# Image rows in tiles of 128 with the first norm inside the stage, and layer 1's values weighed with the attention as weights, on residual tiles by batch pair

## The edit

The first stage takes the image in five tiles of 128 patch rows (the last has 64, and the 16 class tokens stand under them). The text is loaded straight into SBUF. Both are normalised for layer 0 and turned into `xT` in this stage, and the pass that read everything back and normalised it falls out; the residual rows are loaded during layer 0's attention. The patch gain and offset are applied by ScalarE, the projection's bias by a matmul with a row of ones. From layer 0's experts on, the residual lies in 24 tiles by pairs of sequences: the first 128 tokens of each, and a third tile with both remainders of 37 rows, at partitions 0 and 64. In layer 1's attention the attention is the stationary operand and the values move, so the output has tokens on the partitions and is added to `h` from PSUM. The turn back and its copy fall out. Loads and stores of these tiles take four DMAs a group.

```diff
-PT, NPT = 2 * NPATCH, B // 2
 KP = PATCH // 128
+NI = -(-B * NPATCH // 128)
+IMAGE_ROWS = [min(128, B * NPATCH - 128 * j) for j in range(NI)]
+IMAGE_ALL = IMAGE_ROWS[:-1] + [64 + B]
+NG = 4
+TEXT_UNIT = (0, 1, 2, 4, 6, 8, 10, 11)
+IMAGE_UNIT = (3, 5, 7, 9, 12)
...
+class PairRows:
+    rows, count = 128, 3 * (B // 2)
+    load_groups = norm_groups = (range(0, 6), range(6, 12), range(12, 18), range(18, 21), range(21, 24))
...
+    @staticmethod
+    def parts(tile_rows, token_rows, tiles):
+        p0, p1 = tiles.start // 3, tiles.stop // 3
+        inside = tile_rows.rearrange("r (p k) d -> r p k d", k=3)[:, p0:p1]
+        tokens = token_rows.rearrange("(p b s) d -> s p b d", b=2, s=SEQ)[:, p0:p1]
+        for b in range(2):
+            yield inside[:, :, b], tokens[0:MAIN, :, b]
+            yield inside[64 * b:64 * b + REM, :, 2], tokens[MAIN:SEQ, :, b]
...
+                patches(0)
...
+                patches(1)
                 sp.dma_start(w[:], d["tok_w"].rearrange("(c p) n -> p c n", p=128)).then_inc(w_in, 16)
...
+                patches(2)
+                patches(3)
+                patches(4)
...
+                sp.dma_start(h0_b[:, 1 + NPATCH:, :], d["txt"]).then_inc(tok_out, 16)
+                sp.dma_start(m.h0[TOK:TOK + SLOT], d["txt"][0]).then_inc(m.spare_out, 16)
+                for j in range(NI):
+                    sp.wait_ge(placed, j + 1)
+                    for b, first, at, n in image_pieces(j):
+                        sp.dma_start(h0_b[b, 1 + first:1 + first + n, :], tok[at:at + n, j, :]).then_inc(tok_out, 16)
                 sp.wait_ge(cls_done, 1)
...
+                sp.dma_start(h0_b[:, 0, :], tok[64:64 + B, NI - 1, :]).then_inc(tok_out, 16)
+                sp.wait_ge(tok_out, 16 * (2 + sum(len(image_pieces(j)) for j in range(NI))))
...
+                def project(j):
+                    n = IMAGE_ROWS[j]
+                    if j >= 2:
+                        pe.wait_ge(scaled, j - 1)
+                    pe.matmul(ps[0:n, YB + j % 2, 0:D], ones[:, 0:n], bias[:], start=True, stop=False)
+                    pe.wait_ge(xT_ready, j + 1)
+                    for k in range(KP):
+                        last = pe.matmul(ps[0:n, YB + j % 2, 0:D], xT[:, j % 2, k, 0:n], w[:, k, :],
+                                         start=False, stop=(k == KP - 1))
+                    last.then_inc(y_ready, 1)
...
+                def turn_image(j):
+                    u, n = IMAGE_UNIT[j], IMAGE_ALL[j]
+                    pe.wait_ge(image_ready, j + 1)
+                    pe.wait_ge(unit_kept, u - 1)
+                    for c in range(DK):
+                        last = pe.transpose(ps[:, UB + u % 2, c * 128:c * 128 + n], image[0:n, j % 2, c * 128:(c + 1) * 128],
+                                            m.ident[0:n, 0:n])
+                    last.then_inc(unit_ps, 1)
+                pe.wait_ge(small_in, 48)
...
+                def text_scale(q):
+                    act.wait_ge(shift_done, 2 * q // per + 1)
+                    for b in (2 * q, 2 * q + 1):
+                        act.activation(text[:, b, :], text[:, b, :], ACT.Identity, bias=shift[:, b:b + 1], scale=rt[:, b:b + 1])\
+                           .then_inc(text_ready, 1)
...
+                def keep_text(q):
+                    u = TEXT_UNIT[q]
+                    act.wait_ge(unit_ps, u + 1)
+                    pair = m.xT[:, :, q * PAIR:(q + 1) * PAIR].rearrange("p c (b t) -> p b c t", b=2)
+                    act.copy(pair[:, :, :, 1 + NPATCH:], ps[:, UB + u % 2, :].rearrange("p (b c t) -> p b c t", b=2, c=DK))\
+                       .then_inc(unit_kept, 1)
...
+                    whole = [(b, at) for b, first, at, n in image_pieces(j) if n == NPATCH]
+                    b0, a0 = whole[0]
+                    for b, first, at, n in image_pieces(j):
+                        if n < NPATCH:
+                            act.copy(by_batch[:, :, b, 1 + first:1 + first + n], turned[:, :, at:at + n])
+                    if j == NI - 1:
+                        act.copy(by_batch[:, :, :, 0], turned[:, :, 64:64 + B])
+                    act.copy(by_batch[:, :, b0:b0 + len(whole), 1:1 + NPATCH],
+                             turned[:, :, a0:a0 + len(whole) * NPATCH].rearrange("p c (b t) -> p c b t", b=len(whole)))\
+                       .then_inc(unit_kept, 1)
...
+                text_deviation(0)
+                gain(2)
+                token_deviation(0)
+                text_scale(0)
+                text_scale(1)
+                patch_deviation(3)
+                keep_text(0)
+                keep_text(1)
+                text_deviation(1)
+                image_deviation(0)
...
+                def place(j):
+                    n, every = IMAGE_ROWS[j], IMAGE_ALL[j]
+                    dve.wait_ge(mv2_done, j + 1)
+                    dve.scalar_tensor_tensor(tok[0:n, j, :], ps[0:n, YB + j % 2, 0:D], mv2[0:n, j, 0:1], rows[0:n, 0, :],
+                                             ALU.subtract, ALU.mult).then_inc(scaled, 1)
+                    dve.wait_ge(std2_done, j + 1)
+                    dve.reciprocal(r2[0:n, j:j + 1], std2[0:n, j:j + 1]).then_inc(r2_done, 1)
+                    dve.wait_ge(r2_done, j + 1)
+                    dve.wait_ge(scaled, j + 1)
+                    dve.scalar_tensor_tensor(tok[0:n, j, :], tok[0:n, j, :], r2[0:n, j:j + 1], pos[0:n, j, :],
+                                             ALU.mult, ALU.add).then_inc(placed, 1)
+                    dve.wait_ge(placed, j + 1)
+                    dve.bn_stats(st0[0:every, j, :], tok[0:every, j, :]).then_inc(st0_done, 1)
+                    dve.wait_ge(st0_done, j + 1)
+                    dve.bn_aggr(mv0[0:every, j, :], st0[0:every, j, :]).then_inc(mv0_done, 1)
+                def image_norm(j):
+                    n = IMAGE_ALL[j]
+                    dve.wait_ge(std0_done, j + 1)
+                    dve.reciprocal(r0[0:n, j:j + 1], std0[0:n, j:j + 1]).then_inc(r0_done, 1)
+                    dve.wait_ge(r0_done, j + 1)
+                    if j >= 2:
+                        dve.wait_ge(unit_ps, IMAGE_UNIT[j - 2] + 1)
+                    dve.tensor_scalar(image[0:n, j % 2, :], tok[0:n, j, :], mv0[0:n, j, 0:1], r0[0:n, j:j + 1],
...
+                h_t = m.h0[0:TOK].rearrange("(t p) d -> p t d", p=TP)
+                for g, ts in enumerate(GROUPS):
+                    sp.dma_start(m.h[0:TP, ts.start:ts.stop], h_t[:, ts.start:ts.stop]).then_inc(m.h_in[g], 16)
...
-        sp.dma_start(out.rearrange("(t p) d -> p t d", p=TP), m.h[:]).then_inc(m.rows_out, 16)
-        for tiles in GROUPS:
+        for rows, tokens in PairRows.parts(m.h[:], out, range(0, PairRows.count)):
+            sp.dma_start(tokens, rows).then_inc(m.rows_out, 16)
+        for tiles in PairRows.load_groups:
             wait_scaled(sp, tiles.stop - 1)
-            sp.dma_start(m.xrows.rearrange("(t p) d -> p t d", p=TP)[:, tiles.start:tiles.stop, 0:D],
-                         m.xn[:, tiles.start:tiles.stop]).then_inc(m.rows_out, 16)
+            for rows, tokens in PairRows.parts(m.xn[:], m.xrows[:, 0:D], tiles):
+                sp.dma_start(tokens, rows).then_inc(m.rows_out, 16)
...
                     m.attn_want = 16 * len(m.attn_loads)
                     tokenise(nc, sem, m, d)
-                with nc.sbuf_tensor("xn_0", [TP, NT, D], F32) as m.xn:
-                    normalise(nc, sem, m, "_0", shared=True)
                 attend0(nc, sem, m)
...
-                h_t = m.h0[0:TOK].rearrange("(t p) d -> p t d", p=TP)
-                for g, ts in enumerate(GROUPS):
-                    sp.dma_start(m.h[:, ts.start:ts.stop], h_t[:, ts.start:ts.stop]).then_inc(m.h_in[g], 16)
+                sp.wait_ge(h_blank, 2)
+                for g, tiles in enumerate(PairRows.load_groups):
+                    for rows, tokens in PairRows.parts(m.h[:], m.h0[0:TOK], tiles):
+                        sp.dma_start(rows, tokens).then_inc(m.h_in[g], 16)
...
                 def weigh_values(p):
+                    n, bank = p % 2, OB + 2 * (p % 2)
                     pe.wait_ge(attn, p + 1)
                     if p >= 2:
-                        pe.wait_ge(o_sb, p - 1)
+                        pe.wait_ge(added, p - 1)
                     for b in range(2):
-                        bank = OB + 2 * (p % 2) + b
+                        pe.matmul(ps[:, bank, b * D:(b + 1) * D], at[:, n, b * SEQ:b * SEQ + MAIN], v[:, p, b, :],
+                                  start=True, stop=True)
+                    for b in range(2):
+                        pe.matmul(ps[64 * b:64 * b + 64, bank + 1, 0:D], at[:, n, b * SEQ + MAIN:b * SEQ + MAIN + 64],
+                                  v[:, p, b, :], start=True, stop=False, skip_group_check=True)
+                    for b in range(2):
                         rows = slice(64 * b, 64 * b + REM)
-                        for c in range(DK):
```

(297 more changed lines are left out.)

256 lines of the change are left out of this document (115 added, 141 removed).

## The program it belongs to

```python
def _layernorm(x, axis=-1, eps=1e-05):
    m = jnp.mean(x, axis=axis, keepdims=True)
    v = jnp.var(x, axis=axis, keepdims=True)
    return (x - m) / jnp.sqrt(v + eps)
...
def _L0_tok_ref(img, cls_token, cls_pos_embedding, ln1_g, ln1_b, W, bias, ln2_g, ln2_b):
    ...
    x = layernorm(x, ln1_g, ln1_b)
    x = jnp.einsum('bhwp,pd->bhwd', x, W) + bias
    x = layernorm(x, ln2_g, ln2_b)
    pe = posemb_sincos_2d(HP, HP, DIM, x.dtype)
    x = x.reshape(b, HP * HP, DIM) + pe[None]
    ...
    return jnp.concatenate((cls_tokens, x), axis=1)
...
def _L1_attn_ref(x, Wqk, bqk, gamma, beta, Wv, bv, rel_emb):
    ...
    qk = jax.nn.swish(jnp.einsum('bsd,de->bse', x, Wqk) + bqk)
    q = qk * gamma[0] + beta[0]
    k = qk * gamma[1] + beta[1]
    v = jax.nn.swish(jnp.einsum('bsd,de->bse', x, Wv) + bv)
    sim = jnp.einsum('bid,bjd->bij', q, k) * scale
    sim = sim + bias
    attn = laplacian_attn_fn(sim)
    attn = jnp.where(future, 0.0, attn)
    return jnp.einsum('bij,bjd->bid', attn, v)
...
h = _L0_tok_ref(x, ...)
h = jnp.concatenate([h, txt], axis=1)
h = h + _L0_attn_ref(_layernorm(h, axis=-1), ...)
h = h + _L0_ffn_ref(_layernorm(h, axis=-1), ...)
h = h + _L1_attn_ref(_layernorm(h, axis=-1), ...)
h = h + _L1_ffn_ref(_layernorm(h, axis=-1), ...)
```

## The kernel as it stood

| what | before |
|---|---|
| median of 3 runs | 1082.11 us (1077.55 to 1082.85) |
| profiled execution, and its span | 1082.38 us, 1080.6 us |
| TensorE matmul busy | 896.3 us (83%) |
| VectorE busy | 696.5 us (64%) |
| ScalarE busy | 566.8 us (52%) |
| GpSimd busy | 247.1 us (23%) |
| mean DMA rate | 91 GB/s |
| granted TensorE clock, 50 to 60, 60 to 80 us | 0.72, 0.50 of full |
| granted TensorE clock, 720 to 750 us | 0.50 of full |

### Its profile

The page is one execution under the profiler, slowest core; times in us unless marked ns, Lnnn a source line. Parts: engine busy times, 40 slices in busy tenths (PEclk is TensorE's granted clock), DMA queues, the critical chain, the costliest instruction groups (busy, mean ns, idle before and its releaser), DMA issues. The chain is left out here.

```text
span 1080.6 us, 19145 instructions
## 1 busy us (share of the span) xinstructions
PE 896.3 (83%) x6262; PEld 759.2 (70%) x6263; DVE 696.5 (64%) x1651; ACT 566.8 (52%) x1440; POOL 247.1 (23%) x246
## 2 busy tenths in 40 slices
PE   2848999999998863999999955979882259999996
PEld 2527888888887752788888843857581149999885
DVE  4656888888888644676677625465347846776672
ACT  0055988998898441556656515321151146655562
POOL 1401011101100002233333310054102044445522
PEclk9957999999999865999999985965555569999998
DMA  8229000000000363466556534400071026545521
GB/s 253 61 62 312 2 0 1 0 0 0 0 0 1 96 157 137 148 184 192 168 174 194 151 53 100 165 1 0 1 200 51 1 66 165 144 117 127 123 25 20
DMA packets 69181, 98.55 MB, mean 91 GB/s; under 512 B 12530, under 2 KB 56706, under 8 KB 68834
## 3 DMA queue, kind: packets, MB, share of 16 engines
q1 hardware_dynamic: 57618, 82.13, 25.4%
q0 software_dynamic: 11520, 15.88, 8.3%
HBM read 78.35 MB, written 21.87 MB: 93 GB/s over the span
## 5 line engine op out<-in xcount | busy, mean ns | idle before, releaser
L719 ACT ACTIVATE probs<-psum,neg_max 128x165 f32<-128x165 f32 x384 | 139.6, 483 | 23.3 <-DVE neg_max L622 22.6
L622 DVE TENSOR_REDUCE neg_max<-psum 128x3 f32<-128x495 f32 x128 | 85.4, 668 | 42.5 <-PE psum L509 40.7
L1298 PE MATMUL psum<-w,e_hT 128*128 x448 | 101.4, 379 | 1.1 <-ACT e_hT L1335 1.1
L1335 ACT ACTIVATE e_hT<-psum,b1T 128x128 f32<-128x128 f32 x224 | 61.0, 384 | 68.7 <-PE psum L1288 68.6
L2013 PE MATMUL psum<-e_xT,e_w_parts 128*128 128x512 f32 x384 | 92.4, 400 | 2.1 <-DVE e_xT L2080 2.1
L2026 PE MATMUL psum<-e_w_parts,e_hT_high 128*128 128x256 f32 x512 | 93.9, 284 | 0.0
L1298 PEld LDWEIGHTS psum<-w,e_hT 128*128 128x128 f32 x448 | 83.0, 190 | 11.5 <-issue 1.3
L1280 PE MATMUL psum<-w_split,e_xT 128*128 128x512 f32 x336 | 85.9, 405 | 6.1 <-DVE e_xT L1363 3.7
L2051 ACT ACTIVATE e_h<-psum,e_b1T 128x512 f32<-128x512 f32 x64 | 44.1, 689 | 81.1 <-PE psum L2013 73.9
L2013 PEld LDWEIGHTS psum<-e_xT,e_w_parts 128*128 128x128 f32 x384 | 72.6, 191 | 19.5 <-issue 2.5
L369 PE MATMUL psum<-ident,xn 120*128 120x120 f32 x176 | 46.7, 391 | 44.5 <-ACT xn L400 43.4
(11 more groups left out here) (277 smaller groups left out, 2031.3 us busy)
## 6 DMA issues: line engine op xcount, KB each, us to landing
w_raw<-in_w SPq DMA_DIRECT2D x28, 1024.0 KB, 5.0
expert_w<-in_w SPq DMA_DIRECT2D x16, 1024.0 KB, 7.7
w<-in_w SPq DMA_DIRECT2D x8, 1024.0 KB, 12.0
h<-h SPq DMA_DIRECT2D x6, 720.0 KB, 8.4
h<-h SPq DMA_DIRECT2D x6, 600.0 KB, 5.8
normed_rows<-xn SPq DMA_DIRECT2D x4, 720.0 KB, 6.5
out<-h SPq DMA_DIRECT2D x1, 2640.0 KB, 15.5
normed_rows<-xn SPq DMA_DIRECT2D x4, 600.0 KB, 8.1
```

Source lines behind the costliest of these rows:

```text
L622: dve.tensor_reduce(nmax[:, u % 4, :], ps[:, ST + u % 4, 0:3 * SEQ] .rearrange("p (s t) -> p s t", s=3), AX.X, ALU.max, negate=True)\
L719: x = act.activation(p[:, u % 4, :, s], ps[:, ST + u % 4, s * SEQ:(s + 1) * SEQ], ACT.Exp, bias=nmax[:, u % 4, s:s + 1])
L1298: last = pe.matmul(ps[:, YB + n, 0:D], hT[:, c, :], w2f[:, bass.ds(e * (FK * D) + c * D, D)], start=(c == 0), stop=(c == FK - 1))
L1335: last = act.activation(hT[:, f * 4 + c, :], ps[:, TB + f, c * 128:(c + 1) * 128], ACT.Gelu, bias=b1T[:, bass.ds(e * FK + f * 4 + c, 1)])
```

## Timing with the edit

The kernel now needs 1.0% more time.

The changed kernel took 1090.94 us (median of 10 runs, 1089.05 to 1095.23) against 1080.97 us for the kernel before: a ratio of 1.0105, 95% interval 1.0086 to 1.0125. It is about 10 us slower. Its profiled execution took 1090.18 us with a span of 1088.4 us.

The account below looks back on a forecast made before the run. It took an engine relay with a detour through HBM to bound the start, and TensorE layer 1's attention. Its terms summed as 1082 - 25 - 15 + 4 + 6 = 1052 us; it predicted 1053 us, between 1035 and 1070.

Parts of the forecast that it names:

- twenty at 0.5 us an issue: Layer 1's residual load: twenty loads replace four, so normalising starts 7 us later; 3 us of waiting goes, 4 are lost.
- two more tiles a pass and 24 row writes: Norm passes: two more tiles each and 24 row writes in place of five cost 6 us over two passes.
- the two terms: The load of the residual, 4 us lost, and the extra tiles and row writes, 6 us over two passes.
- The way to end slower: ScalarE's fixed order keeps the first stage long, VectorE hides TensorE's gain, issues add 12 us: 1094 us; slower 0.03.
- a gain of 25 us: First stage: reload and normalising pass leave the path, norms partly return, half given back as stalls; attention starts near 56 us.
- 15 us were forecast: Layer 1's attention: eight pairs each fall about 1.65 us, 13 us, plus 2 us at the tail.
- twelve equal passes: Weighing in layer 1's attention: twelve passes of 256 columns, at twice 0.23 us, 5.5 us; it keeps about its 5.3 us.
- the forecast 7.2: Time of one pair in layer 1's attention, 8.87 us before, forecast to fall by about 1.65 us.

## Looking back

### Why the prediction was wrong

**The main cause.** The forecast was 1053 us and faster; the kernel took 1090.94 us and is slower. The new tiles move each pair's two remainders of 37 rows in transfers of their own, and such a transfer runs on one of the 16 DMA engines: 24 GB/s at a DMA share of 0.07, with one packet of 1 KB under way at a time, against 346 GB/s and sixteen packets for the 128-row transfers beside it. The queue that issues the transfers then waits behind it: the longest issue of a load took 3.30 us, and 0.47 us with the remainders cut at 32. All remainders together are 592 rows of 1 KB, 25 us a pass at that rate, and there are three passes: one load of the residual and two writes, of the output and of the normalised rows. The load's stretch grew from 5.94 to 28.26 us and the third norm with its writes from 30.05 to 63.87 us, 56 us together. Cutting 37 rows into 32 and 5, with half as many transfers again, gave 1048.38 us; cutting them into 31 and 6, with the same number of transfers and the same bytes, gave 1086.82 us. So the row count of a transfer costs the time, and not the number of transfers or their bytes. The cut at 32 gives back 42 us; with it the same two stretches are still 12 us longer than before (14.54 and 33.67 us), and no run takes those apart.

The Trainium skill, page "DMA: Bandwidth & Descriptors", section "Why a DMA increments its semaphore by 16 and not by 1", gives a rule: the engines that share a transfer are the largest number up to 16 that divides the slowest dimension (the outermost with more than one element) on both sides. By that rule 37 and 31 rows get one engine, 32 and 128 get sixteen, and 120 get fifteen. The traces agree: the DMA share is 0.07 for 37 and for 31 rows, 1.03 for 128, and 1.01 to 1.02 while rows in pieces of 32 and 128 are written. While the kernel before writes 120-row tiles (791 to 795 us), thirteen to fifteen packets are under way for most of the time and sixteen for 5%.

**The step that failed.** The prediction priced the loads by their number, twenty at 0.5 us an issue, and lost 4 us there; for two more tiles a pass and 24 row writes it added 6 us over two passes of norm. In their place stood 22.3 us and 33.1 us. It took every issue to cost about the same: 0.5 us has no measured row behind it, four transfers of 120 rows having taken 3.01 us to issue, 0.75 us each. An issue has no fixed price here: one line of the changed program issued twenty writes at 0.35 to 11.6 us each. The missing term is the time that the 37-row transfers themselves run, and the issues' wait behind them. With the remainders cut at 32 and 5, thirty loads were issued in 12.68 us, 0.42 us each, and the two terms together measured 12 us against the 10 forecast. That this kernel's 1048.38 us lie near the forecast is in part luck: the changed kernel's first stage gained 7.5 us less than forecast and its attention 17.7 us more.

**The way to end slower.** The prediction named 1094 us, by issues at 0.75 us each beside a first stage and an attention that gain nothing. The time came out near that by luck, for it went another way: stage and attention gained 50 us, and the stretches with the transfers lost 56.

**The first stage.** Right in direction, forecast too large: a gain of 25 us was expected, with layer 0's attention starting near 56 us; it starts at 63.75, a gain of 17.5. The stage put alone into the kernel before gave 1063.97 us against 1079.11, so the gain is real and nothing later takes it back. Where the other 7.5 us went was only read: between 40 and 60 us VectorE is busy for 12.17 of 20 us, TensorE for 13.29 and ScalarE for 10.08, so no engine is busy throughout, which fits tiles that still pass from engine to engine in turn; which of these waits counts was not tried.

**Layer 1's attention.** Right in direction, and sized at less than half: 15 us were forecast, 32.7 came. The weighing was priced at twelve equal passes, 5.5 us at the lower clock. At the higher clock it takes 2.22 us (from 737.64 to 739.86 us), the four passes with 128 columns of weights 1.06 us and each four with 64 columns about 0.58. The Trainium skill, page "TensorEngine Tiling (Array Packing)", section "Performance Considerations", has it that a stationary operand of 64 columns allows two column tiles. The trace fits that: such passes, which go to the lower and then to the upper half of the output, take 0.55 of the time of the wide ones; no run varied the columns alone. At the lower clock twice 2.22 and the scores' 1.68 would be about 6.1 us a pair (an estimate from these rows) in place of the forecast 7.2. The rest goes with the granted clock, which was 0.50 in the loop of before (2.4 GHz being 1.00) and is 1.00 from 730 to 750 us; there a pair takes 4.37 us, and VectorE, busy for 10.00 of 10 us, is the limit. Why the clock was granted was not tried. No run has this part alone; the kernel with the remainders cut at 32, which has both parts, is 15.6 us faster than the one with the first stage alone, although the stretches with its transfers are 12 us longer than before.

### What to carry to other kernels

Before a tile layout is changed, look at the outermost dimension of every transfer that it makes: 37 rows cost about fourteen times the time per byte of 128 rows here (24 against 346 GB/s), and cutting off 5 of them brought 42 us. A transfer's price holds only for its shape, so a price read from 120 rows says nothing of 37. And a block that ends for all engines together can't end before the last issue of a blocked queue: here the last router matmuls began at 786.78 us, and the block ended with the last issue of a write, at 819.32.

### What was not expected of the hardware

Moving one row between the two pieces of a remainder, 32 and 5 or 31 and 6, changes a kernel of 1.05 ms by 38 us. A slow transfer also holds up the issue of those behind it on the same queue: one write took 11.6 us to issue, and with the remainders cut at 32 the longest issue of that line was 2.27 us. TensorE's granted clock rose to 1.00 in a loop in which TensorE is less busy than before (8.44 of 10 us from 730 to 740 us, and 5.47 from 740 to 750), where it had been 0.50 at 9.91 to 10.00 of 10 us; this is seen in the rows and left unexplained.
